# Three reordered stages of an eight-core language-model block: key bias, stacked attention sums and channel mix

**Trace summary.** How to read it: one execution, slowest core, us unless ns; L and a number is a source line. 1 busy time by engine, 2 the same in 40 slices (tenths; PEclk the granted TensorE clock), 3 DMA queues, 4 the chain that set the end, 5 groups by cost and what they waited for, 6 DMA issues and landing times.

```text
span 87.1 us, 1237 instructions; the slowest of 8 cores (83.2 to 87.1 us)
## 1 busy us (share of the span) xinstructions
PE 74.2 (85%) x425; PEld 63.2 (73%) x425; DVE 53.4 (61%) x130; ACT 41.9 (48%) x84; POOL 39.2 (45%) x46
## 2 busy tenths in 40 slices
PE   0499999999799758969978932999999999999980
PEld 0378748999273317739867921999997998999970
DVE  3725984599999999296997299423463954400120
ACT  5006305909999995375763890333021187173000
POOL 3678660299799999306073987222011030000000
PEclk9999995699999999999999999579999999999999
DMA  0485056188992000000000000000000000010111
GB/s 1 64 178 182 9 124 234 26 239 178 298 307 93 2 0 0 0 0 4 0 0 0 8 0 0 0 0 0 0 0 0 0 0 11 0 45 0 45 45 45
DMA packets 2646, 4.66 MB, mean 53 GB/s; under 512 B 618, under 2 KB 1992, under 8 KB 2640
## 3 DMA queue, kind: packets, MB, share of 16 engines
q1 hardware_dynamic: 2416, 4.47, 18.9%
q0 software_dynamic: 224, 0.12, 0.6%
HBM read 4.48 MB, written 0.39 MB: 56 GB/s over the span
## 4 chain that ended last, share of the span: by engine, by line
PE 62%; DVE 16%; POOL 10%; issue 4%; ACT 2%; DMA 2%; DVEq 0%; POOLq 0%
PE ps_o L1012 11%; PE ps_t L953 6%; PE ps_t L1012 4%; PE ps_c L884 4%; PE ps_c L885 4%; PE ps_c L880 3%; PE ps_c L879 3%; PE ps_c L882 3%; POOL resid L310 3%; PE ps_o L904 3%; POOL ev L288 3%; DVE act_a L622 3%; DVE act_b L625 2%; DMA ids<-in_ids 2%; DVE stats L549 2%
## 5 line engine op out<-in xcount | busy, mean ns | idle before, releaser
L269 POOL TENSOR_TENSOR rstd<-var_arg,minus_half 128x2 f32<-128x2 f32 x7 | 5.2, 743 | 19.3 <-DVE var_arg L566 14.0
L953 PE MATMUL ps_t<-still 128*128 128x512 f32 x15 | 5.7, 531 | 3.4 <-DVE still L773 3.4
L1012 PE MATMUL ps_o<-vf_w,work 128*128 128x192 f32 x48 | 8.3, 326 | 0.0
L468 ACT ACTIVATE work<-ps_c,vecs 128x256 f32<-128x256 f32 x12 | 5.7, 474 | 4.7 <-PE ps_c L885 3.5
L466 ACT ACTIVATE work<-ps_c 128x256 f32<-128x256 f32 x12 | 4.3, 386 | 7.6 <-PE ps_c L885 5.5
L1012 PEld LDWEIGHTS ps_o<-vf_w,work 128*128 128x128 f32 x48 | 7.7, 190 | 0.0
L953 PEld LDWEIGHTS ps_t<-still 128*128 128x128 f32 x15 | 3.7, 264 | 4.9 <-DVE still L773 3.4
L318 POOL TENSOR_TENSOR work<-work 128x256 f32<-128x256 f32 x6 | 3.6, 615 | 4.0 <-ACT work L466 4.0
L330 POOL DMA_INDIRECT h<-in_table,rows x4 | 4.3, 1084 | 1.5 <-issue 1.5
L310 POOL TENSOR_SCALAR resid<-h,rstd,shift 128x192 f32<-128x192 f32 x4 | 4.8, 1210 | 0.0
L734 DVE TENSOR_TENSOR work<-work 128x256 f32<-128x256 f32 x6 | 2.4, 423 | 3.6 <-ACT work L466 3.5
(11 more groups left out here) (228 smaller groups left out, 245.1 us busy)
## 6 DMA issues: line engine op xcount, KB each, us to landing
raw_kf<-in_w_kf SPq DMA_DIRECT2D x1, 768.0 KB, 5.5
raw_in<-in_w_in SPq DMA_DIRECT2D x1, 768.0 KB, 7.9
vf_w<-in_w_vf SPq DMA_DIRECT2D x1, 576.0 KB, 10.3
out_w<-in_w_out SPq DMA_DIRECT2D x1, 576.0 KB, 11.3
raw_qkv<-in_w_qkv SPq DMA_DIRECT2D x1, 384.0 KB
out<-resid SPq DMA_DIRECT2D x4, 96.0 KB, 1.6
raw_qkv<-in_w_qkv SPq DMA_DIRECT2D x1, 320.0 KB
wo_w<-in_w_wo SPq DMA_DIRECT2D x1, 288.0 KB, 3.6
```

Of the source, the lines that this page charges most:

```text
L269: g.tensor_tensor(rstd[:, e, k, :], var_arg[:, e, k, :], minus_half[:], ALU.pow)\
L468: a.activation(hid[:, m, half(h)], bank[:, 0:HT], ACT.Gelu, bias=vecs[:, B_IN + m:B_IN + m + 1])\
L953: mm(bank, still[:, 0:P], still[:], start=True, stop=True)
L1012: ins = mm(o, hid[:, m, j * P:(j + 1) * P], w[:, m, :], start=(m == 0), stop=(m == NH - 1))
```

**Old kernel.**

- time, median of 3 runs (range): 88.61 us (87.85 to 88.92)
- the profiled execution's own time: 88.89 us
- its span, slowest core (core 1): 87.1 us, mean granted clock 0.961
- spans of cores 0 to 3: 86.5, 87.1, 85.7, 83.5 us; clock 0.980, 0.961, 0.980, 1.000
- spans of cores 4 to 7: 83.2, 83.4, 83.7, 86.2 us; clock 1.000, 1.000, 1.000, 0.980
- busy, core 1: PE 74.2, PEld 63.2, VectorE 53.4, ScalarE 41.9, GpSimd 39.2 us
- granted clock of core 1 in 12-14, 14-16, 16-18 us: 0.86, 0.50, 0.79
- granted clock of core 1 in 54-56, 56-58 us: 0.60, 0.55
- granted clock of core 4 in every stretch: 1.00

**Computes.**

```python
h = table[ids]                                  # 8000 x 192
x = layernorm(h)
# attention part: RWKV-like, both directions of time
g = layernorm(x) * ln1_w + ln1_b
k, v, sr = g @ Wk_a.T, g @ Wv_a.T, sigmoid(g @ Wr_a.T)
# forward and backward scans (a, b, m), decay w = decay/T, and u = first/T
y = (ef*af + eb*ab + ec*v) / (ef*bf + eb*bb + ec)
x = x + (sr * y) @ Wo_a.T
# channel mix
g = layernorm(x) * ln2_w + ln2_b
x = x + sigmoid(g @ Wr_f.T) * (square(relu(g @ Wk_f.T)) @ Wv_f.T)   # hidden 768
h = h + x
# feed forward
h = h + gelu(layernorm(h) @ in_weight.T + in_bias) @ out_weight     # hidden 768
```

**Patch.** Key bias: the row of key biases was copied from one partition and multiplied by a row of ones (contraction over 1 partition); now all 128 partitions are copied and multiplied by `pick`, whose first row is ones and the rest zeros. ScalarE copies it behind the two high parts of the other weights instead of ahead of them. Seven of the `keep_warm` products of the opening are gone. On GpSimd and VectorE the norms' small steps, `take_bias`, `row_variances` and a low part of the weights change places.

Stacked sums: the stacked states are weighed before the scans of G, their sums are made on TensorE before `forward_num`, and the numerator bank of B moves to another PSUM bank; eight products of zeros are added into the open sum of `num_bank["A1"]` behind `forward_den`, and four `keep_warm` products of 256 columns stand in front of `attention_out`.

Channel mix: `full_a` and `full_b`, the scaled and shifted rows that the low parts are taken from, move from SBUF into free PSUM banks; the transposes of `mix1` come before the last two chunks of the first half on TensorE, with the matching order on ScalarE; on GpSimd `square(0)` comes ahead of the two `second_residual`, and the `first_residual` calls come earlier.

```diff
--- before.py
+++ after.py
@@ -87,10 +87,9 @@
         out_w = sb("out_w", [P, NH, C])
         bias_qkv = sb("bias_qkv", [P, 3])
         bias_half = sb("bias_half", [P, 3])
-        key_row, ones = sb("key_row", [1, 2 * P]), sb("ones", [1, T])
+        key_rows, pick = sb("key_rows", [P, 2 * P]), sb("pick", [P, T])
         ln1b_rep = sb("ln1b_rep", [P, 2, P])
         eps = sb("eps", [P, 1])
-        full_a, full_b = sb("full_a", [P, HT]), sb("full_b", [P, HT])
         minus_half = sb("minus_half", [P, 2])
 
 
@@ -138,7 +137,11 @@
         swap_bank, f_arg_bank, g_weight_bank, s_weight_bank = ps_o[:, 1], ps_c[:, 3], ps_c[:, 2], ps_c[:, 1]
         den_bank = {"B": ps_o[:, 0, 0:HT], "A0": ps_t[:, 0, 0:HT], "A1": ps_t[:, 0, HT:T]}
         den_both = ps_t[:, 0, :]
-        num_bank = {"B": ps_o[:, 1, 0:HT], "A0": ps_c[:, 3, 0:HT], "A1": ps_t[:, 1, 0:HT]}
+        num_bank = {"B": ps_c[:, 1, 0:HT], "A0": ps_c[:, 3, 0:HT], "A1": ps_t[:, 1, 0:HT]}
+
+        def full_banks(event):
+
+            return ps_o[:, 0, 0:HT], ps_t[:, 1, 0:HT] if event == "mix0" else ps_o[:, 1, 0:HT]
 
         def ring_bank(event):
             return ps_c[:, (RING_ORDER.index(event) + 1) % 4]
@@ -150,7 +153,7 @@
         stored, opened = sem("stored"), sem("opened")
         key_row_filled, key_row_ready, key_in = sem("key_row_filled"), sem("key_row_ready"), sem("key_in")
         full_ready = sem("full_ready")
-        rest_high, rest_low, ones_ready, eps_ready = (sem("rest_high"), sem("rest_low"), sem("ones_ready"),
+        rest_high, rest_low, pick_ready, eps_ready = (sem("rest_high"), sem("rest_low"), sem("pick_ready"),
                                                       sem("eps_ready"))
         h0_cleared, rows_ready, wu_ready = sem("h0_cleared"), sem("rows_ready"), sem("wu_ready")
         qkv_high, qkv_low, kf_high, kf_low = sem("qkv_high"), sem("qkv_low"), sem("kf_high"), sem("kf_low")
@@ -332,31 +335,32 @@
                     in_offset=bass.IndirectOffsetOnAxis(ap=rows[:, j:j + 1], axis=0),
                     bounds_check=VOCAB - 1, oob_is_err=False).then_inc(gathered[j], 16)
             inv_sqrt("qkv0", 1)
+            inv_sqrt("qkv1", 1)
+            pool.wait_ge(normed_ready, 2)
             pool.wait_ge(rest_high, 2)
             g.tensor_tensor(qkv_w[:, 1, OTHERS], raw_qkv[:, 0, OTHERS], qkv_w[:, 0, OTHERS].bitcast(F32),
                             ALU.subtract).then_inc(rest_low, 1)
-            inv_sqrt("qkv1", 1)
             inv_sqrt("qkv0", 0)
             inv_sqrt("qkv1", 0)
             first_shift(0)
             first_shift(1)
+            first_residual(0)
             low_part(kf_w, raw_kf, kf_high, kf_low, 0)
             low_part(kf_w, raw_kf, kf_high, kf_low, 1)
             weigh_values(0)
-            first_residual(0)
+            first_residual(1)
             weigh_centre(centre_a, "A_centre", vA, slice(0, T))
             weigh_values(2)
             weigh_state(0, st_den, "F_den")
             weigh_values(1)
             weigh_state(0, st_num, "F_num")
             weigh_centre(centre_s, "S_centre", vS, half(0))
-            first_residual(1)
             low_part(rf_w, raw_rf, rf_high, rf_low, 0)
             low_part(rf_w, raw_rf, rf_high, rf_low, 1)
             inv_sqrt("mix1")
+            square(0)
             second_residual(0)
             second_residual(1)
-            square(0)
             low_part(in_w, raw_in, in_high, in_low, 0)
             low_part(in_w, raw_in, in_high, in_low, 1)
             square(1)
@@ -473,11 +477,11 @@
             act.wait_ge(key_in, 16)
             for part in range(2):
                 a.activation(qkv_w[:, 2 * part, KEYS], raw_qkv[:, part, KEYS], ACT.Identity).then_inc(qkv_high, 1)
-            act.wait_ge(key_row_filled, 1)
-            a.activation(key_row[:], key_row_bank[0:1, 0:2 * P], ACT.Identity).then_inc(key_row_ready, 1)
             act.wait_ge(qkv_in, 16)
             rest_part(1)
             rest_part(0)
+            act.wait_ge(key_row_filled, 1)
+            a.activation(key_rows[:], key_row_bank[:, 0:2 * P], ACT.Identity).then_inc(key_row_ready, 1)
             act.wait_ge(ident_in, 16)
             a.activation(minus_eye[:], ident[:, 0:P], ACT.Identity, scale=-1.0).then_inc(minus_eye_ready, 1)
             round_high("qkv0")
@@ -493,8 +497,8 @@
             take(vS[low, :], "vrB", low, bias_qkv)
             take(vS[up, :], "vrB", low, bias_qkv, slice(None, None, -1))
             weights("F")
+            weights("S")
             decay_factors(1)
-            weights("S")
             weights("G")
             weights("S_centre")
             take(rB[low, :], "vrB", up, bias_half, half(0), func=ACT.Tanh, scale=0.5)
@@ -510,9 +514,11 @@
             inv_sqrt("mix0")
             a.preload_act_table_set("gelu_and_others")
             round_high("mix0")
-            for m in range(NH):
+            for m in range(4):
                 take_ring(f"kf0.{m}")
             round_high("mix1")
+            for m in range(4, NH):
+                take_ring(f"kf0.{m}")
             take_ring("gate0")
             high_part(in_w, raw_in, in_high, 1)
             for m in range(NH):
@@ -612,14 +618,14 @@
             def split_shifted(event):
 
                 e, (bank_a, bank_b), c = LN.index(event), ln_banks(event), half(int(event[-1]))
-                up = slice(64, P)
+                (full_a, full_b), up = full_banks(event), slice(64, P)
                 dve.wait_ge(t_filled, e + 1)
                 v.tensor_scalar(full_b[up, :], bank_b[up, c], vecs[up, LN2_W + 1:LN2_W + 2],
                                 vecs[up, LN2_B + 1:LN2_B + 2], ALU.mult, ALU.add).then_inc(full_ready, 1)
                 dve.wait_ge(high_ready, 2 * e + 1)
-                after(v.tensor_scalar(full_a[:], bank_a[:, c], vecs[:, LN2_W:LN2_W + 1], vecs[:, LN2_B:LN2_B + 1],
+                after(v.tensor_scalar(full_a, bank_a[:, c], vecs[:, LN2_W:LN2_W + 1], vecs[:, LN2_B:LN2_B + 1],
                                       ALU.mult, ALU.add))
-                v.tensor_tensor(act_a[:, 1, c], full_a[:], act_a[:, 0, c].bitcast(F32), ALU.subtract)\
+                v.tensor_tensor(act_a[:, 1, c], full_a, act_a[:, 0, c].bitcast(F32), ALU.subtract)\
                     .then_inc(low_ready, 1)
                 dve.wait_ge(high_ready, 2 * e + 2)
                 v.tensor_tensor(act_b[0:64, c], full_b[up, :], act_b[up, c].bitcast(F32), ALU.subtract)\
@@ -778,7 +784,8 @@
                 step(v.memset(st_den[:, s, first:first + 1], 0.0))
                 step(v.memset(st_num[:, s, first:first + 1], 0.0))
             v.memset(eps[:], EPS).then_inc(eps_ready, 1)
-            v.memset(ones[:], 1.0).then_inc(ones_ready, 1)
+            after(v.memset(pick[:], 0.0))
+            v.memset(pick[0:1, :], 1.0).then_inc(pick_ready, 1)
             dve.wait_ge(vecs_in, 16)
             v.tensor_scalar(wu[:], vecs[:, DECAY:DECAY + 4], 1.0 / T, None, ALU.mult).then_inc(wu_ready, 1)
             dve.wait_ge(wu_ready, 1)
@@ -793,14 +800,14 @@
             v.tensor_tensor(qkv_w[:, 3, OTHERS], raw_qkv[:, 1, OTHERS], qkv_w[:, 2, OTHERS].bitcast(F32),
                             ALU.subtract).then_inc(rest_low, 1)
             tile_mean("qkv1", 0, row_statistics("qkv1", 0))
-            take_bias()
             variances("qkv1", tile_mean("qkv1", 1, row_statistics("qkv1", 1)))
             normalise("qkv0", h0)
+            take_bias()
             normalise("qkv1", h0)
+            row_variances("qkv0")
+            row_variances("qkv1")
             split_low("qkv0")
             split_low("qkv1")
-            row_variances("qkv0")
-            row_variances("qkv1")
             dve.wait_ge(wu_ready, 2)
             maxima(0)
             distance(0)
@@ -815,10 +822,10 @@
             scan_num(0)
             scan_den(2)
             scan_num(2)
+            weigh_state_s(st_den, "S_den")
+            weigh_state_s(st_num, "S_num")
             scan_den(1)
-            weigh_state_s(st_den, "S_den")
             scan_num(1)
-            weigh_state_s(st_num, "S_num")
             weigh_state_g(st_den, "G_den")
             weigh_state_g(st_num, "G_num")
             gate_values("B")
@@ -935,7 +942,7 @@
             def stacked(bank, state, name):
 
                 pe.wait_ge(dve_prod_ready, nth(DVE_PRODUCTS, name))
-                pe.wait_ge(st_ready, nth(STATES, "S_num" if name == "S_den" else "G_num"))
+                pe.wait_ge(st_ready, nth(STATES, "S_num"))
                 add(bank, eye, state[:, 2, half(0)], first=True)
                 add(bank, swap, state[:, 2, half_rev(0)])
 
@@ -950,7 +957,12 @@
             def keep_warm(bank, n):
 
                 for _ in range(n):
-                    mm(bank, still[:, 0:P], still[:], start=True, stop=True)
+                    mm(bank, still[:, 0:P], still[:, 0:bank.shape[-1]], start=True, stop=True)
+
+            def add_zeros(bank, n):
+
+                for _ in range(n):
```

(23 more changed lines are left out.)

**Predicted.** The kernel was taken as a chain from TensorE through VectorE, GpSimd and ScalarE and back. 1.0 + 0.8 + 1.8 = 3.6 us, about 4.8 on the slowest core; 88.6 - 4.8 + 0.4 = 84.2, lowered to 83.9 us (82.0 to 86.2).

**Effect.** Change in run time: -7.3%.

The changed kernel takes 82.16 us (median of 4 runs, 82.02 to 82.23) beside 88.75 us (87.85 to 88.92) for the kernel before: a ratio of 0.927, 95% interval 0.921 to 0.934. The forecast was 83.9 us, in a range of 82.0 to 86.2. The measured time lies 0.16 us inside the lower end of that range.

What follows compares the result with a forecast made beforehand.

Steps and rivals of the forecast that it cites:

- TensorE's zero products delayed the first transposes by about 1.0 us: Opening: without zero products nobody needs and with earlier norm steps, the transposes and all behind come about 1.0 us earlier.
- the earlier stacked sums bring 0.8 us: Attention sums: earlier stacked sums gain at most VectorE's 1.72 us idle time; eight zeros and TensorE's queue leave 0.8 us.
- the low parts fall to 0.45 us and TensorE's waits go: Channel mix, second half: one source in PSUM gives low parts of about 0.45 us, waits covered; 1.8 us on core 4.
- The comparison behind the step: Channel mix: the same low-part operation was said to take 0.42 us on core 4 without GpSimd's subtraction beside it.
- the slowest core gains only 1.2 us more than a core at full clock by its longer waits: Channel mix: core 1 gains up to 3 us against 1.8 us on core 4, so 1.2 us more.
- 0.3 us by the clock given back: Slowest core: the likeliest time was put at 83.9 us instead of 84.2 us for the clock given back.
- 0.4 us come back as waits elsewhere: Whole kernel: some 0.4 us of the summed gain was taken off for waits that appear elsewhere.
- the loss of zero products might lower the clock in the opening: Opening: six fewer zero products idle TensorE, every core's clock falls, gain is lost: 89.5 us; slower by over 2%: 0.03.

**Why the forecast held, and which of its terms were mis-sized.**

**The main cause.** The kernel got 6.6 us faster (88.75 to 82.16 us, by a factor of 0.927), on the slowest core of the two profiles chiefly in the channel mix. There, GpSimd's subtractions of 1.8 us on SBUF had held VectorE's short subtractions of the low parts (1.40 and up to 2.07 us in place of 0.42), TensorE had waited, and on some cores its clock then fell. From the first attention product to the first product with the `vf` weights the changed kernel takes 14.5 us on every core read; before it took 16.8 us on a core at full clock, 18.4 us on one that lost the clock and 20.0 us on one that also had the longest hold. The slowest of the eight cores, which sets the metric, gained 5.5 us here, where a core that never lost its clock gained 2.35; both pay 0.84 us back right behind. The rest of the slowest core's 6.7 us is 1.5 us between the first transpose and the attention (0.6 by the earlier sums, 0.9 by its clock) and 0.55 us in the opening (core 1 before against core 5 after). That the hold is the cause was shown by moving only the scaled rows to PSUM in the kernel before: the low parts took 0.42 us inside a running subtraction of GpSimd, the stretch shrank by 1.37 us, and the kernel went from 87.61 to 85.76 us. At full clock that place alone is worth 1.4 us and the whole new mix 1.5. With only the mix put back, the changed kernel took 83.6 to 83.9 us when no core lost clock and 85.1 to 87.4 us when some did. The median was 84.53 us, 2.4 us above the changed kernel, so the mix alone doesn't hold the whole gain. Of the core executions 84 of 136 had a mean clock of 0.98 or less in the kernel before and 10 of 32 with the old mix alone; what made the falls rarer there is not shown.

**That TensorE's zero products delayed the first transposes by about 1.0 us: right on the core that was read.** They start at 11.97 us instead of 12.96 there, and 0.8 to 2.4 us earlier over the eight cores. The zero products were not taken out by themselves, and the small steps of the norm moved too; the rows of before show three of them filling 12.15 to 12.96 us. What the forecast didn't see is that the opening also decides whether GpSimd's early residual rows fit into an idle time of 4.3 us. With the old opening and all else new the kernel took 85.68 us, 3.5 us more: 1.66 us of it lie between the first transposes and the attention, and the rest is that the transposes start later, by 1.05 us on the core with the least and 2.04 us on the one with the most.

**That the earlier stacked sums bring 0.8 us, what is left of 1.72 us of idle time behind eight zero products of 0.9 us: right in kind, a little too much.** They brought 0.62 us. The idle time of VectorE shrank from 1.72 to 1.07 us, not to nothing, as TensorE ends the stacked sums late. Without the zeros this stretch is 0.91 us shorter and the kernel takes 81.3 us, so the size of 0.9 us was right, though the working was not: three 512-column products took 0.96 us in the kernel before, and half of that length each makes 1.3 us for eight. The four zero products ahead of the attention fell into a wait, as forecast. The clock stayed full without them, so here they bought nothing that these runs show.

**That the low parts fall to 0.45 us and TensorE's waits go: right; the place in PSUM was credited for too much.** The low parts take 0.42 and 0.43 us, and the stretch gave 2.35 us against 1.8 forecast. The comparison behind the step was misread: the core whose second low part took 0.42 us had the same company, a GpSimd subtraction of 2.12 us that began 0.01 us before, and only won the meeting. With the rows back in SBUF under the new order the low parts still took 0.42 us and the kernel 82.5 us. The new order alone takes GpSimd's long operations away from the low parts. Either remedy works alone; in PSUM the rows were worth 1.37 us under the old order and about 0.2 us under the new one. The forecast 1.8 us less the 0.4 us of new waits is 1.4 us, and 1.5 us were measured (2.35 less 0.84), so two misses cancel there.

**That the slowest core gains only 1.2 us more than a core at full clock by its longer waits, and 0.3 us by the clock given back: these are the terms that were mis-sized.** It gained 3.6 us more (87.1 to 80.4 against 83.2 to 80.1). The longer low part was worth 1.65 us (2.07 - 0.42). The clock was worth 1.5 us in the mix and 0.9 us behind the opening, 2.4 us against 0.3. (Together that is 4.1 us; 0.4 us less came out because the slowest core of before had begun its transposes early.) The profile of before held the total: core 1 lay 3.9 us behind core 4, and all cores run the same work, so a change that ends the causes of the lag could return nearly all of it. This is the main reason why the forecast of 83.9 us was 1.7 us too high. The measured time lies only 0.16 us inside the range, so that the range held with this term so far off owes something to luck.

**That 0.4 us come back as waits elsewhere: right in kind, 0.84 us in size.** GpSimd's two subtractions for the next weights and the second residual additions now lie beside VectorE's squares, which also read two SBUF operands. The six squares take 7.42 us instead of 4.88 (single ones 0.43 to 2.04 us), and VectorE gets to the first gating at 55.30 us, 3.97 us behind the first `vf` product, before 2.23 us. With the old mix in the changed kernel this stretch took 13.95 us, with the new one 14.78. The hold was moved, not removed.

**That the loss of zero products might lower the clock in the opening: it didn't.** No core of the changed kernel fell under a mean of 0.997. With the key bias back at a contraction over one partition, 31 of 32 core executions kept the clock too, so the wider contraction isn't what keeps it in the main. With the whole old opening put back, 27 of 32 kept it; the other five were at 0.979, and none of them was profiled, so where they fell isn't known. What in the opening of before let the clock fall on some cores (0.86 and 0.50 in 12 to 16 us on core 1) stays open.

**The clock as a cause.** In the traces of before the clock fell on four cores behind a stretch in which TensorE was busy for 2.6 us or less of four, and stayed full on four others with the same 2.6 us. The Trainium skill, TensorE: Matmul & The Clock Gate, Part 1, has it that the array's clock is halved after idleness and restored by activity; the trace agrees that it falls behind the wait and is back some 3 us later. No core fell in the mix in any profiled kernel without the long wait. That the wait decides alone isn't so: four cores of before kept the clock behind it, and so did all eight cores of the changed kernel with the old mix (TensorE busy for 2.6 us of four there too).

**What to carry to other kernels.**

Where a metric is the slowest of equal cores, first read how far the slowest lies behind the fastest and where they part: what removes the cause can give the slowest core most of it. When a short VectorE operation on two SBUF operands shows lengths of 0.4 and 1.4 to 2.1 us in one kernel, look at what GpSimd started just before; put one operand in PSUM or move the GpSimd operation, and then look for the next VectorE operation that it now meets, as it may cost part of what was won (here 2.36 us won and 1.03 us lost by the move, 1.37 us won and nothing lost by the place). A part that is put back alone may cost more than it had brought, so weigh the parts of a change by stretches of the timeline and not by their undoing alone.

**What the runs showed of the hardware that was not expected.**

- The hold works both ways, and hundredths of a microsecond decide it. When VectorE's recorded start was within 0.01 us of GpSimd's (six cores) it ran its 0.42 us and GpSimd's subtraction grew from 1.8 to 2.1 us; when it was 0.02 or 0.04 us behind (one core each), it waited and took 2.07 or 2.04 us. That alone sets two cores of the same program 1.65 us apart.
- TensorE's eight products of zeros of 256 columns put 0.95 us between two sums, about 0.12 us each, although TensorE had stood idle for 0.46 us ahead of the first of these sums: an open sum filled with zeros isn't free when the next sum's inputs are ready.
- The same wait of TensorE in the mix (busy 2.61 of 4 us) was followed by the lower clock on cores 2 and 7 and by the full clock on cores 3 to 6 of the same execution.
